# A gated graph layer with its row normalisations moved between engines and between units

## What was changed

The change touches layer C only. The first normalisation of both groups is done on ScalarE, into `y2`, at the end of ScalarE's step (`first_normed`). The multiplication with gamma and the addition of the residual are done on VectorE for whole groups, one step later, between the links of the chain of the next unit. The statistics of the second normalisation follow there, one ahead of `msgT` and one behind it, and their chain runs a step after. ScalarE's second scaling (`normed_of`) comes two steps later than before and moves to the first half of its step. The selection matrices of both groups are built a step ahead, in four buffers instead of two. The loads of message blocks are issued ahead of those of node rows. Cut to its core:

```diff
-        sel = [sb(f"sel{s}", [P, J, P]) for s in range(2)]
+        sel = [sb(f"sel{s}", [P, J, P]) for s in range(SLOTS)]
...
-        norm1 = sb("norm1", [P, SLOTS, J, D])
...
             def step_c(C, r, u):                                   # VectorE
-                chain = last or unit_at(r, u, 2)
+                scaled, old, gone = unit_at(r, u, 2), unit_at(r, u, 3), unit_at(r, u, 5)
...
+                def second_stats(i):
+                    if scaled:
+                        g = member(scaled, i)
+                        dve.wait_ge(C["y2"], upto(*g))
+                        row_stats(y2[:, g[1]], other["stats"][:, 1, i], C["stats2"])
+
                 waits = []
                 if last:
                     first_sum(member(last, 1), mine["stats"][:, 0, 1])
                     waits.append(("stats", upto(*member(last, 1))))
-                if old := unit_at(r, u, 2):
+                if old:
                     waits.append(("stats2", upto(*member(old, 1))))
-                scales = Scales(mine if chain else None, no, C, 2 * PAIR, waits, off=J)
-                if pair:
-                    build(member(pair, 1), C, scales.go)
-                moments = mine["stats"][:].rearrange("p n g t (e s) -> p (n g t e) s", s=3)
-                if last:
-
-                    a, b = member(last, 0), member(last, 1)
-                    sa, sb_ = a[1] % SLOTS, b[1] % SLOTS
-                    for j in range(J):
+                if gone:
+                    waits.append(("out", upto(*member(gone, 1))))
+                scales = Scales(mine if last or old else None, unit_number(r, u), C, 2 * PAIR, waits)
+                scales.go()
+                if pair and after:
+                    for i in range(2):
+                        build(member(after, i), C, scales.go)
                         scales.go()
-                        ins = v.scalar_tensor_tensor(norm1[:, sa, j, :], y[:, sa, j, :], moments[:, j:j + 1, 1], gamma[:, 0, :], ALU.subtract, ALU.mult)
-                    ins.then_inc(C["w"], 1)
+                if scaled:
+                    for i in range(2):
+                        g = member(scaled, i)
+                        dve.wait_ge(C["normed"], upto(*g))
+                        v.tensor_tensor(y2[:, g[1]], y2[:, g[1]], gamma[:].to_broadcast([P, J, D]), ALU.mult).then_inc(C["wb"], 1)
+                        scales.go()
+                        dve.wait_ge(C["wb"], upto(*g))
+                        v.tensor_tensor(y2[:, g[1]], y2[:, g[1]], xin[g[1]][:], ALU.add).then_inc(C["y2"], 1)
+                        scales.go()
+                scales.go()
+                second_stats(0)
                 scales.end()
-                if last:
-                    if gone:
-                        dve.wait_ge(C["out"], upto(*member(gone, 1)))
-                    dve.wait_ge(C["chain"], no * LINKS)
-                    dve.wait_ge(C["w"], unit_upto(*last))
-                    for j in range(J):
-                        ins = v.scalar_tensor_tensor(y2[:, sa, j, :], norm1[:, sa, j, :], mine["rstd"][:, j:j + 1], xin[a[1]][:, j, :], ALU.mult, ALU.add)
-                    ins.then_inc(C["y2"], 1)
-                    dve.wait_ge(C["normed"], unit_upto(*last))
-                    v.tensor_tensor(norm1[:, sb_], norm1[:, sb_], gamma[:].to_broadcast([P, J, D]), ALU.mult).then_inc(C["wb"], 1)
-                    dve.wait_ge(C["y2"], upto(*a))
-                    row_stats(y2[:, sa], other["stats"][:, 1, 0], C["stats2"])
-                    dve.wait_ge(C["wb"], unit_upto(*last))
-                    v.tensor_tensor(y2[:, sb_], norm1[:, sb_], xin[b[1]][:], ALU.add).then_inc(C["y2"], 1)
-                    dve.wait_ge(C["y2"], upto(*b))
-                    row_stats(y2[:, sb_], other["stats"][:, 1, 1], C["stats2"])
                 if tile and not C["any"]:
                     dve.wait_ge(C["half"], unit_upto(*tile))
                     v.scalar_tensor_tensor(msgT[:], gate[:], 1.0, half_msg[:], ALU.add, ALU.mult).then_inc(C["msgT"], 1)
                     stage_tile(unit_at(r, u, -STAGED), C)
+                second_stats(1)
                 if pair:
                     first_sum(member(pair, 0), other["stats"][:, 0, 0])
-                    if after:
-                        build(member(after, 0), C)
...
-                run_units(dve, lambda r, u: step_c(C, r, u), STAGED, 2)
+                run_units(dve, lambda r, u: step_c(C, r, u), STAGED, 5)
...
             def step_c(C, r, u):                                   # ScalarE
...
+                normed_of(0)
                 if pair:
                     hidden(member(pair, 0), 0)
                     nodes(member(pair, 1), 1)
-                first_normed()
+                normed_of(1)
                 if tile:
                     act.wait_ge(C["logits"], unit_upto(*tile))
                     a.activation(gate[:], by_j(banks[3]), ACT.Tanh, bias=half_gate_bias[:, 0:1], scale=0.5)
                     act.wait_ge(C["gatemm"], unit_upto(*tile))
                     a.activation(half_msg[:], by_j(banks[0]), ACT.Identity, bias=half_bm[:, 0:1], scale=0.5).then_inc(C["half"], 1)
-                normed_of(0, range(J))
-                normed_of(1, range(2))
+                first_normed(0, range(J))
+                first_normed(1, range(2))
                 if pair:
                     hidden(member(pair, 1), 1)
                 if after:
                     nodes(member(after, 0), 0)
-                normed_of(1, range(2, J))
+                first_normed(1, range(2, J))
...
-                run_units(act, lambda r, u: step_c(C, r, u), AHEAD, 2)
+                run_units(act, lambda r, u: step_c(C, r, u), AHEAD, 4)
```

More of the change, by code:

```diff
@@ L241, in gnn_kernel @@
         src_idx, dst_idx = ([i[:, c, :] for i in index] for c in range(2))
-        sel = [sb(f"sel{s}", [P, J, P]) for s in range(2)]
+        sel = [sb(f"sel{s}", [P, J, P]) for s in range(SLOTS)]
         hT = [sb(f"hT{s}", [P, J, P]) for s in range(2)]
         hid = [sb(f"hid{s}", [P, J, P]) for s in range(2)]
-        ysum = sb("ysum", [P, BODY, J, D])
+        ysum = sb("ysum", [P, SLOTS + BODY, J, D])
         y, y2 = ysum[:, 0:SLOTS], ysum[:, SLOTS:]
-        norm1 = sb("norm1", [P, SLOTS, J, D])
         srcT = sb("srcT", [P, J, P])
@@ L288, in gnn_kernel @@
         GIN = "index built agg hT mm1 hid mm2 out"
-        A = {**layer_sems("a", GIN + " y"), "x": x, "w1": weights["W1a"], "b1": bias["b1a"], "w2": weights["W2a"], "norm": False, "any": False, "no": 0}
+        A = {**layer_sems("a", GIN + " y"), "x": x, "w1": weights["W1a"], "b1": bias["b1a"], "w2": weights["W2a"], "norm": False, "any": False, "no": 0, "sels": 2}
         B = {**layer_sems("b", GIN + " y stats chain normed", outs=BODY), "res": slot_sems("b_res", BODY),
-             "x": h1, "w1": weights["W1b"], "b1": bias["b1b"], "w2": weights["W2b"], "b2": brow_bf["b2b"], "norm": True, "any": False, "no": 1}
+             "x": h1, "w1": weights["W1b"], "b1": bias["b1b"], "w2": weights["W2b"], "b2": brow_bf["b2b"], "norm": True, "any": False, "no": 1, "sels": 2}
         C = {"name": "c", "outs": SLOTS, **sems("c", "index built edgeT edges logits gatemm half msgT msgmm msg xT xTs sumT aggT w1 hid w2 y "
-                                      "stats chain normed w wb y2 stats2 out"),
+                                      "stats chain normed wb y2 stats2 out"),
              "in": slot_sems("c_in", UNITS), "res": slot_sems("c_res", UNITS), "gathered": slot_sems("c_gathered", UNITS), "att": slot_sems("c_att", UNITS),
-             "msgs": slot_sems("c_msgs", UNITS), "blocks": slot_sems("c_blocks"), "stored": slot_sems("c_stored"), "x": x1, "any": False, "no": 2}
+             "msgs": slot_sems("c_msgs", UNITS), "blocks": slot_sems("c_blocks"), "stored": slot_sems("c_stored"), "x": x1, "any": False, "no": 2, "sels": SLOTS}
         A_any, B_any, C_any = ({**L, "any": True} for L in (A, B, C))
@@ L549, in build @@
                     goes_to = dst_local[:, bass.ds(span_base(r, u) + n, 1)]
-                    last = v.tensor_scalar(sel[u % 2][:, :, r0:r1], local_node[:, :, q0:q0 + r1 - r0], goes_to, None, ALU.is_equal)
+                    last = v.tensor_scalar(sel[u % L["sels"]][:, :, r0:r1], local_node[:, :, q0:q0 + r1 - r0], goes_to, None, ALU.is_equal)
                     if r1 < P:
@@ L619, in begin_c @@
             def begin_c(C):
-                build((0, 0), C)
+                for g in range(2):
+                    build((0, g), C)
             def edge_sums(L):
                 if L["no"] == 2:
-                    v.memset(norm1[0:ROWS, 0, 0, :], 0.0).then_inc(G["zero"], 1)
+                    v.memset(y2[0:ROWS, 0, 0, :], 0.0).then_inc(G["zero"], 1)
                 with dve.Fori(0, ROW) as t:
@@ L703, in step_c @@
                 tile, pair, last, after = unit_at(r, u, -AHEAD), unit_at(r, u, 0), unit_at(r, u, 1), unit_at(r, u, -1)
-                chain = last or unit_at(r, u, 2)
-                no = unit_number(r, u)
```

(33 more changed lines are left out.)

## What the kernel has to compute

```python
gate_logits = e[src] @ Ws + bs + (e[dst] @ Wd + bd) + (a @ Wa + ba)
msg = sigmoid(gate_logits) * (e[src] @ Wm + bm)
agg = segment_sum(msg, dst, num_segments=50000)
h = silu(concatenate([e, agg], -1) @ W1 + b1)
x = e + h @ W2 + b2
y = (x - mean(x)) * rsqrt(var(x) + 1e-5) * gamma + beta     # first normalisation, by row
out = layernorm(e + y)                                       # residual, second normalisation, by row
```

## The kernel as it stood

| | before |
|---|---|
| median of three runs | 1441.43 us |
| profiled execution, its own time | 1442.39 us |
| its span | 1440.6 us |
| TensorE busy over the span | 88% |
| VectorE busy over the span | 79% |
| ScalarE busy over the span | 60% |
| between 1100 and 1200 us (in layer C): TensorE, VectorE, ScalarE busy | 96.46, 92.90, 76.01 us |
| TensorE's granted clock in that stretch | 1.00 |

### One profiled run, no edit

The page is one execution under the profiler, slowest core; times in us unless marked ns, Lnnn a source line. Parts: engine busy times, 40 slices in busy tenths (PEclk is TensorE's granted clock), DMA queues, the critical chain, the costliest instruction groups (busy, mean ns, idle before and its releaser), DMA issues.

```text
span 1440.6 us, 31260 instructions
## 1 busy us (share of the span) xinstructions
PE 1273.3 (88%) x7565; PEld 990.9 (69%) x7565; DVE 1144.1 (79%) x4247; ACT 859.7 (60%) x1815; POOL 925.7 (64%) x958
## 2 busy tenths in 40 slices
PE   1599999999879999999993999999999999999983
PEld 0487777777758877777772577777677777767762
DVE  5366656556539999999993499999999999999996
ACT  0133333333317777777774577777777777777765
POOL 5577777777577777777767776666666666666200
PEclk9999999999979999999996999999999999999996
DMA  5466666666467888888864666665666666666531
GB/s 79 131 203 212 201 203 208 201 206 202 155 224 234 283 270 267 275 264 282 267 213 135 201 189 200 200 188 190 201 196 193 195 196 188 192 197 197 167 122 57
DMA packets 198248, 287.47 MB, mean 200 GB/s; under 512 B 46090, under 2 KB 82768, under 8 KB 198198
## 3 DMA queue, kind: packets, MB, share of 16 engines
q1 hardware_dynamic: 155190, 224.36, 46.4%
q0 software_dynamic: 30400, 62.37, 17.7%
q10 hardware_dynamic: 12608, 0.20, 0.6%
HBM read 197.20 MB, written 89.60 MB: 199 GB/s over the span
## 4 chain that ended last, share of the span: by engine, by line
DVE 32%; PE 31%; issue 13%; DMA 11%; ACT 6%; POOL 6%; DVEq 1%; POOLq 0%; ACTq 0%; SPq 0%
PE bank L841 9%; DVE stats L557 7%; PE bank L849 6%; PE bank L860 6%; POOL xsrc L1090 5%; DMA xsrc<-in_x,index 5%; ACT norm L1041 5%; DMA xsrc<-h,index 4%; PE bank L844 4%; DVE ysum L712 3%; DVE sel L550 3%; PE bank L937 2%; DVE ysum L748 2%; DVE rstd L598 2%; DVE msgT L753 2%
## 5 line engine op out<-in xcount | busy, mean ns | idle before, releaser
L1090 POOL DMA_INDIRECT xsrc<-h,index x270 | 267.5, 991 | 95.0 <-issue 68.3
L976 ACT ACTIVATE outt<-ysum,off,rstd 128x128 f32<-128x128 f32 x784 | 322.8, 489 | 5.4 <-DVE off L592 5.4
L1090 POOL DMA_INDIRECT xsrc<-in_x,index x270 | 257.1, 952 | 94.2 <-issue 69.5
L550 DVE TENSOR_SCALAR sel<-consts,dst_local 128x188 f32<-128x188 f32 (+6 forms) x1026 | 284.7, 316 | 0.4 <-issue 0.3
L1090 POOL DMA_INDIRECT esrc<-x,tile_index x196 | 187.9, 959 | 150.9 <-DVE tile_index L541 97.7
L841 PE MATMUL bank<-sel,xsrc 128*128 128x188 f32 (+6 forms) x1368 | 228.7, 307 | 58.7 <-DMA xsrc<-in_x,index 34.6
L841 PEld LDWEIGHTS bank<-sel,xsrc 128*128 128x128 f32 x1368 | 207.1, 193 | 68.9 <-issue 58.3
L1090 POOL DMA_INDIRECT edst<-x,tile_index x196 | 194.8, 994 | 64.4 <-issue 59.1
L557 DVE BATCH_NORM_STATS2 stats<-ysum 128x6 f32<-128x256 f32 x588 | 222.6, 420 | 5.0
L991 ACT ACTIVATE hid<-bank,col_b1a 128x512 f32<-128x512 f32 x98 | 67.3, 687 | 229.9 <-PE bank L849 229.9
L659 DVE COPY hT<-bank 128x512 f32<-128x512 f32 x98 | 67.8, 691 | 138.1 <-PE bank L844 138.1
(11 more groups left out here) (133 smaller groups left out, 2422.5 us busy)
## 6 DMA issues: line engine op xcount, KB each, us to landing
xin<-in_x SPq DMA_DIRECT2D x98, 256.0 KB, 3.5
xin<-h SPq DMA_DIRECT2D x98, 256.0 KB, 3.6
xres<-in_x SPq DMA_DIRECT2D x98, 256.0 KB, 4.1
xin<-x SPq DMA_DIRECT2D x98, 256.0 KB, 3.4
h<-outt SPq DMA_DIRECT2D x97, 256.0 KB
x<-outt SPq DMA_DIRECT2D x97, 256.0 KB
out_dram<-outt SPq DMA_DIRECT2D x97, 256.0 KB, 2.1
xsrc<-msgs SPq DMA_DIRECT2D x270, 64.0 KB
```

The lines of the kernel that those rows point to most:

```text
L550: last = v.tensor_scalar(sel[u % 2][:, :, r0:r1], local_node[:, :, q0:q0 + r1 - r0], goes_to, None, ALU.is_equal)
L976: last = a.activation(outt[u % L["outs"]][:, j, :], value[:, j, :], ACT.Identity, bias=ln["off"][:, c:c + 1], scale=ln["rstd"][:, c:c + 1])
L1090: g.indirect_dma_start(dest, None, rows, bass.IndirectOffsetOnAxis(ap=index, axis=0)).then_inc(done, 16)
```

## Forecast, written ahead of the run

TensorE's order was to bound layer C: 0.3 us a unit over 46 units saves 14 us, the drain costs about 6, steps without tiles return 3, sum 11 us: 1430 us, 8 times in 10 between 1421 and 1440.

## On the chip

Run time went down by 1.8%.

The changed kernel takes 1415.48 us (four runs, 1413.47 to 1415.79), the kernel before 1441.03 us in the same comparison. The ratio is 0.9818 with a 95% interval of 0.9801 to 0.9836: 26 us less, well over twice the 11 us that were forecast. The spans of the two profiled executions differ by as much, 1440.6 and 1414.0 us.

What follows compares the result with a forecast made beforehand.

Steps and rivals of the forecast that it cites:

- TensorE's order becomes the limit: Layer C: with msgT about a microsecond early, TensorE's matmuls, the rest of its 12.1 us a unit, set the unit.
- At most 0.44 us a unit to be had: Layer C: TensorE's only wait, for msgT, 24 times, 10.5 us in all, is the most the change can gain.
- Only 0.3 of it, since ScalarE is tight: Layer C: six first-normalisation rows precede group b's hidden activation on ScalarE; 0.3 us a unit over 46 units, 14 us.
- VectorE's saved work: VectorE's step in layer C: 1.1 us less work a unit, and the 0.45 us wait for ScalarE's norm goes.
- The drain: Last sum to the end, 18 us: a longer ScalarE queue adds about 6 us.
- The steps without tiles: Last steps of layer C: they give back 3 us of the longer drain.
- The way to a slower kernel: Layer C: late chain, ScalarE's rows delay hidden activation and message-bank copy; 0.2 us a unit more plus drain, 1454 us; slower 0.11.

## Review

### Why the prediction was right in kind and too small

**The main cause.** One unit of the gated layer fell from 12.63 to 11.95 us because a round trip between VectorE and TensorE was opened. VectorE had 10.2 us of in-order work, with a wait of 0.47 us for ScalarE in it, from the sum of a unit's second group to the end of `msgT`; TensorE then had 2.3 us left, and VectorE's next sum waited for those. With the change the first part is 8.2 us, `msgT` is there 1.5 us before TensorE takes it, and TensorE's own order of 11.95 us sets the unit. With `msgT` alone moved to the end of VectorE's step in the changed kernel, the kernel took 1447.4 us, against 1443.1 us of the kernel before on the same chip. The whole gain was gone, with the work of every engine unchanged; the way from that sum to the end of `msgT` was 10.3 us again.

**TensorE's order becomes the limit: right.** TensorE was busy 300.00 of 300 us, and no wait of it was listed.

**At most 0.44 us a unit to be had: wrong, and this is the step that failed.** The prediction took the idle time of TensorE's matmuls that the profile puts down to their wait for `msgT`, 10.5 us in 24 units, for the whole price of that wait. By the starts of the matmuls the wait cost 0.53 us in front of the message product and 0.11 us behind it, against 0.37 us of shown idle in the same unit. The difference is the 0.16 us by which the product otherwise starts before the record of the transposes has ended, and the 0.11 us by which its first weight load otherwise runs ahead of it. The trace of the kernel before had the right price in another row: its weight loads waited 16.2 us for `msgT` in the same 24 units, 0.68 us each. The measured term is 0.68 us a unit over 44 units, 30 us, where 14 us were forecast. The Trainium skill, Perfetto Trace Analysis, Identifying the Most-Contended Engine, says that matmul busy time is no good measure of how near TensorE is to its limit, and that the busy time of weight loads is a better one. This trace agrees: the former rose by 3.6% and the latter by 5.5%, from 212.11 to 223.67 us in 300, where the units came 5.7% faster.

**Only 0.3 of it, since ScalarE is tight: wrong in size.** The prediction took 0.14 us a unit off, since six rows of the first normalisation now stand ahead of the hidden activation that TensorE needs. ScalarE has 6% of idle time left and still keeps up: the hidden activation of the second group ended at 1186.87 us, and its second layer started at 1187.29 us without a gap. The discount was not paid.

**VectorE's saved work: not what set the gain.** The prediction counted 1.1 us less work and 0.45 us less waiting together. With 1.3 us of additions put back into each unit, behind `msgT`, the changed kernel took 1414.2 us, the same. With the wait for ScalarE filled by reordering in the kernel before, and no work saved, it took 1427.5 us against 1441.9. What counted was the length of the path from group b's sum to `msgT`. VectorE's whole step counted only in that it has to fit into TensorE's 11.95 us, and there the shorter step may have a small part: the steps of the kernel before, less their listed waits (12.0 us in 300), are 12.1 us long, with waits too short to be listed still in it. So at most some 0.15 us a unit, or 7 us, needed a shorter step as well, an estimate from these numbers that no run tests. With `msgT` moved ahead and the wait filled, both in the kernel before, it took 1427.2 us against 1443.1, and its trace shows TensorE waiting for ScalarE instead, for the hidden activation and the copy of the message bank. So 14 to 16 us of the 26 can be had by order alone. For the rest that trace points to ScalarE's wait for the chain and to the length of VectorE's step. The change takes both out by letting the normalisations run one and two units later; which of them the rest hangs on, no run shows.

**The drain: right.** About 6 us more were forecast, and 5.2 us were measured (17.8 to 23.0 us from the last sum to the end). The steps without tiles gave back 1.6 us, not 3.

**The way to a slower kernel** was that ScalarE's rows hold up the hidden activation. It did not happen, but it is near: with 2.5 us of additions in each VectorE step TensorE waited for just that activation and the kernel took 1443.2 us, in a single run.

### What to carry to other kernels

Where two engines wait for each other once a unit, follow the round trip: from the operation that ends it on the one engine, through everything that stands in order on it, to the operand that the other engine needs, and back. Move that operand ahead of all that does not feed it, and let what can be late run a unit later; taking work off the engine gains nothing where that work does not lengthen the trip and the engine has time to spare. Price a stall of TensorE by the distance between starts of the same matmuls with and without it, or, where there is only one trace, by what its weight loads waited for other engines, and not by the idle time of its matmuls.

### What the runs showed of the hardware

A stall of TensorE can leave hardly a trace in the busy time and waits of its matmuls. With the wait for ScalarE filled in the kernel before, TensorE was busy 299.37 of 300 us and its matmuls had 0.2 us of listed waits, while a unit took 12.33 us, 0.38 us more than the 11.95 us of the same matmuls undisturbed. The weight loads had 8.7 us of waits for other engines there, 0.36 us a unit. In the kernel before they had 0.68 us a unit where 0.68 was lost, with both reorderings 0.40 where 0.38 was lost, and with `msgT` ahead alone 0.40 where 0.47 was lost. In the changed kernel with `msgT` moved back they had 0.72 where 0.69 was lost, and with four additions 0.77 where 0.65 was lost.

Four 128x128 transposes have a record of 0.60 us in a row, and the next matmul starts 0.44 us after them where nothing holds it. So a delay of 0.31 us between two starts showed as 0.15 us between the recorded end and the next start, and as no listed wait of a matmul. The Trainium skill, Perfetto Trace Analysis, Tensor Engine Instruction, says that the end of a TensorE record is estimated and not observed. No run here can show that.
